# TensorE's program for layer 2 of a two-layer graph-attention kernel, written out for eight passes instead of looped

## The chip, the cores and the metric

The kernel runs on one core of one Trainium2 chip. The metric is the device time of one execution in microseconds (us); a median over several executions is given.

## What is computed

Two graph-attention layers over 4096 nodes with 128 features, each behind a layer norm and a ReLU, each added to its input. `adj` is a 4096 x 4096 int32 matrix in which about one entry in 256 is 1. Layer 2 has two heads of 64 features:

```python
    h = jnp.maximum(_layernorm(x, axis=-1), 0.0)
    x = x + _L0_gnn_ref(h, inlayer2, adj, W, b, w1, b1, w2, b2)      # layer 1
    h = jnp.maximum(_layernorm(x, axis=-1), 0.0)
    x = x + _L1_gnn_ref(h, adj, W1, b1, W2, b2, W3, b3, a)           # layer 2
    ...
    # _L1_gnn_ref, s1 and s2 being two projections of h per head:
    e = jax.nn.leaky_relu(s1[:, None, :] + s2[None, :, :], ALPHA)
    e = jnp.where(adj[:, :, None] == 1, e, NEG)
    att = jax.nn.softmax(e, axis=1)
    h_prime = jnp.einsum('ijh,jhc->ihc', att, W3h)
```

Exp of a leaky ReLU of a sum is one of two products, according to the sign of the sum. So the kernel needs no 4096 x 4096 exponentials: for each target row it sums weighted values over the neighbours with a positive sum and, apart from these, over those with a negative sum, and puts the two sums together with two factors.

## The kernel before

The five engines run programs of their own and meet at semaphores. The code calls the layers `L0` and `L1`; here they are layer 1 and layer 2.

**Layer 2 is done in eight passes**, numbered p = 0 to 7. A pass is one block of 1024 target rows (`WB`; `NW` = 4 blocks b) and one head `hh`: pass 2b is block b with head 0, pass 2b + 1 the same block with head 1. A pass goes over the 4096 source nodes in `NG` = 8 units g of 512. In each unit

- ScalarE writes signs (+1 or -1) of the logits, four tiles of 128 x 1024 (L257, `scalar_signs1`). In most passes two of the 32 tiles are left to VectorE (`vector_sign1`, L359);
- VectorE turns a megabyte of raw `adj` into bytes (L343), ands it with the signs (L370, which gives the positive mask) and takes an xor (L374, the negative mask); the xor's semaphore, `mask_ready`, releases TensorE;
- TensorE multiplies the two masks with the values (`tensor_unit1`): 8 target tiles `k` x 4 source tiles x 2 masks = 64 matmuls of 128 x 130 (L394). In unit 0 a matmul with `vmean` (L389) opens each of the eight PSUM banks.

The masks lie in a ring of four units, so VectorE can be up to some units ahead of TensorE, not more. At the end of a pass all eight banks are read out in two halves of four. ScalarE takes the low part of a half (L476, `scalar_low1`) when TensorE's last unit has done those four tiles, then VectorE adds the high part (L488, `vector_high1`), which raises `banks_free` for the four banks; TensorE waits for that before it opens them in the next pass. ScalarE does its two reads between signs of unit 1 of the next pass, VectorE its two behind unit 0 of the next pass. Some more VectorE steps on the result (L497 to L516) lie in units 1 to 4, and the next pass's L481 in between.

All engines' programs for layer 2 have the shape of pass 0, a loop over b = 1 to 3 with passes 2b - 1 and 2b in its body, and pass 7. SyncE loads `adj` and rows of logits in a loop over b of its own. For TensorE the shape is in `tensor_core1`, the function of the change. Layer 1's `tensor_core` has a loop, too, over seven blocks with 8 units of 32 matmuls (L429) in its body.

Of the kernel before, what the change touches and what calls it, by code (L numbers as in the profile page):

```python
# [22 lines left out]
NW = N // WB  # L23
KW = WB // P
G = 4
NG = T // G
# [22 lines left out]
def gat_program(nc, x_d, adjT_d, adj_d, x2T_d, W_d, b_d, w12_d, b12_d,  # L49
                W1_d, W2_d, W3T_d, pb1_d, pb2_d, pb3_d, a_d, out_d):  # L50
    ctx = ExitStack()
    with ctx:
# [135 lines left out]
        def xy5(L):  # L188

            H, Wd = L["H"], L["Wd"]  # L190
            return xy[:, 0:T * H * 4 * Wd].rearrange("p (t h k r w) -> p t h k r w", h=H, k=2, r=2, w=Wd)
# [85 lines left out]
        def mask1(g, kind):  # L277

            return mask[:, g % RING, 2 * kind:2 * kind + 2, :].rearrange("p h i -> p (h i)")
# [97 lines left out]
        def tensor_unit1(pe, p, hh, g, first):  # L377
            v = xy5(L1)
            if first:
                pe.wait_ge(L1["xy_ready"], g + 1)  # L380
            pe.wait_ge(L1["mask_ready"], NG * p + g + 1)
            pe.sem_inc(L1["pe_begun"], 1)
            for k in range(KW):
                if g == 0 and not first and k % 4 == 0:

                    pe.wait_ge(L1["banks_free"], KW * p - KW + k + 4)
                    pe.sem_inc(L1["pe_begun"], 1)
                if g == 0:
                    nc.tensor.matmul(bank[k][:, 0:130], tiny[0:1, :], vmean[0:1, hh, :, :], start=True, stop=False,  # L389
                                     skip_group_check=True)  # L390
                for j in range(G):
                    c = slice(j * WB + k * P, j * WB + (k + 1) * P)
                    for kind in range(2):
                        mm = nc.tensor.matmul(bank[k][:, 130 * kind:130 * kind + 130], mask1(g, kind)[:, c],  # L394
                                              v[:, G * g + j, hh, kind, :, :], start=False,
                                              stop=g == NG - 1 and j == G - 1, skip_group_check=True)
                if g == NG - 1:
                    mm.then_inc(L1["tiles_done"], 1)
            if g < NG - 1:
                mm.then_inc(L1["mask_used"], 1)  # L400

        def tensor_core1(pe):
            for g in range(NG):
                tensor_unit1(pe, 0, 0, g, True)
            with pe.Fori(1, NW) as b:
                for g in range(NG):
                    tensor_unit1(pe, 2 * b - 1, 1, g, False)
                for g in range(NG):
                    tensor_unit1(pe, 2 * b, 0, g, False)
            for g in range(NG):  # L410
                tensor_unit1(pe, 2 * NW - 1, 1, g, False)

        def tensor_unit(pe, L, b, g, first):
            v = xy5(L)
# [931 lines left out]
        def _(pe):  # L1346
# [94 lines left out]
            def factored1():  # L1441
                tensor_vsum(pe, L1, range(T)).then_inc(L1["vsum_mm"], 1)
                pe.wait_ge(L1["vsum_ready"], 1)
                tensor_core1(pe)
# [40 lines left out]
```

## Time and profile before

| what | value |
|---|---|
| median of 3 runs (lowest to highest) | 621.66 us (621.27 to 622.69) |
| the profiled execution: its own time | 619.66 us |
| its span, first to last instruction | 617.9 us |
| TensorE (PE) busy | 557.6 us, 90% of the span |
| VectorE (DVE) busy | 545.7 us, 88% |
| ScalarE (ACT) busy | 467.6 us, 76% |
| mean granted TensorE clock | 0.951 |

Busy shares are means over the whole span. Where an engine is idle, the profile names what ended the idle time in front of an instruction ("<- DVE mask L374"); "issue" is idle time for which it shows no releaser. The granted clock is 1.00 at TensorE's upper level (2.4 GHz) and 0.50 at its lower one (1.2 GHz).

### The profile page before, as it was taken

The page shows a single profiled execution, that of the slowest core. Times are in us where ns is not written, and L with a number is a line of the kernel's source. Part 1 is how long each engine was busy: PE and PEld are TensorE (multiplying, and loading weights), DVE is VectorE, ACT ScalarE, POOL GpSimd, SP SyncE. Part 2 cuts the span into 40 slices and gives each one's busy share as a digit, 9 for nine tenths or more (in the row PEclk, how much of TensorE's full clock was granted, in tenths as well). Part 3 has the DMA queues.
Part 4 walks back from the last instruction along what each step waited for, and adds up shares of the span by engine and source line. Part 5 has one row for each costly group of instructions (what it writes and reads, how often), then busy time and mean ns, then how long its engine had stood idle before and what let it go on. Part 6 is the DMA issues. An engine that isn't in the chain of part 4 may idle for free.

```text
span 617.9 us, 16612 instructions
## 1 busy us (share of the span) xinstructions
PE 557.6 (90%) x6535; PEld 500.9 (81%) x6535; DVE 545.7 (88%) x974; ACT 467.6 (76%) x625; POOL 22.2 (4%) x20
## 2 busy tenths in 40 slices
PE   4979999999999999997549899998899969999994
PEld 4648888888888888887538788897798968989994
DVE  3599998989899999958899999998997989879893
ACT  0579995959596776913487889898987989589860
POOL 1200001010010101010000000000000000000000
PEclk9989999999999999999667899999799986999998
DMA  8876398989898888950488877949786587852000
GB/s 271 294 256 211 107 344 286 304 279 315 280 302 280 300 281 273 329 203 3 128 315 304 311 268 242 337 165 342 258 274 239 181 319 248 294 178 82 3 19 21
DMA packets 64185, 145.92 MB, mean 236 GB/s; under 512 B 5568, under 2 KB 13440, under 8 KB 64128
## 3 DMA queue, kind: packets, MB, share of 16 engines
q1 hardware_dynamic: 59392, 142.72, 68.1%
q10 hardware_dynamic: 4736, 2.36, 1.4%
q8 instruction: 46, 0.75, 0.5%
q14 instruction: 11, 0.09, 0.0%
HBM read 142.94 MB, written 2.13 MB: 235 GB/s over the span
## 4 chain that ended last, share of the span: by engine, by line
PE 69%; DVE 18%; issue 9%; ACT 1%; DMA 1%; DVEq 0%; SPq 0%; ACTq 0%
PE banks L429 37%; PE banks L394 26%; DVE mask L370 3%; DVE mask L374 3%; PE banks L1363 2%; DVE f1bc L343 1%; DVE featT L343 1%; DVE comb_fix L497 1%; PE banks L1368 1%; DMA featT<-in_inlayer2T 1%; PE banks L389 1%; ACT sign L257 1%; PE banks L772 1%; DVE tb L742 1%; DVE xy L750 1%
## 5 line engine op out<-in xcount | busy, mean ns | idle before, releaser
L394 PE MATMUL banks<-xy,mask 128*128 128x130 f16 x4096 | 261.1, 224 | 9.1 <-DVE mask L374 6.2
L394 PEld LDWEIGHTS banks<-xy,mask 128*128 128x128 fp8e4 x4096 | 245.7, 99 | 17.1 <-issue 11.7
L257 ACT ACTIVATE sign<-edge,nfc 128x1024 int8<-128x1024 f32 x237 | 248.4, 1135 | 0.0
L429 PE MATMUL banks<-xy,mask 128*128 128x258 f16 x2048 | 232.2, 274 | 4.6 <-DVE mask L321 4.3
L429 PEld LDWEIGHTS banks<-xy,mask 128*128 128x128 fp8e4 x2048 | 200.0, 98 | 35.8 <-issue 5.2
L233 ACT ACTIVATE sign<-f1bc,nfc 128x512 int8 (+1 forms) x256 | 160.6, 719 | 0.1
L303 DVE TENSOR_SCALAR edge<-raw 128x2048 int8<-128x2048 int32 x64 | 77.9, 1220 | 0.0
L458 ACT ACTIVATE tb<-banks,uvcur 128x258 f32<-128x258 f32 x32 | 15.1, 473 | 57.5 <-PE banks L429 57.5
L313 DVE TENSOR_TENSOR mask<-edge,sign 128x512 int32<-128x512 int32 x64 | 43.5, 680 | 1.9 <-ACT sign L233 0.8
L321 DVE TENSOR_TENSOR mask<-edge,mask 128x512 int32<-128x512 int32 x64 | 43.8, 684 | 0.1
L370 DVE TENSOR_TENSOR mask<-f1bc,sign 128x1024 int32<-128x1024 int32 x32 | 38.8, 1212 | 1.8 <-ACT sign L257 1.8
L370 DVE TENSOR_TENSOR mask<-featT,sign 128x1024 int32<-128x1024 int32 x32 | 39.0, 1219 | 0.7 <-PE banks L394 0.7
L374 DVE TENSOR_TENSOR mask<-featT,mask 128x1024 int32<-128x1024 int32 x32 | 39.0, 1220 | 0.2
L374 DVE TENSOR_TENSOR mask<-f1bc,mask 128x1024 int32<-128x1024 int32 x32 | 39.1, 1220 | 0.1
L343 DVE TENSOR_SCALAR f1bc<-raw 128x2048 int8<-128x2048 int32 x32 | 38.8, 1222 | 0.1
L343 DVE TENSOR_SCALAR featT<-raw 128x2048 int8<-128x2048 int32 x32 | 38.7, 1221 | 0.0
L476 ACT ACTIVATE tb<-banks 128x520 f32<-128x520 f32 x16 | 9.7, 603 | 35.8 <-PE banks L394 35.2
L389 PE MATMUL banks<-vmean,tiny 1*128 1x130 f16 x64 | 15.6, 243 | 20.2 <-issue 9.8
L488 DVE TENSOR_TENSOR acc<-banks,tb 128x520 f32<-128x520 f32 x16 | 11.1, 698 | 23.6 <-ACT tb L476 23.6
L616 POOL TENSOR_TENSOR rstd<-vare,mhalf 128x4 f32<-128x4 f32 (+1 forms) x12 | 21.4, 1786 | 264.3 <-DVE vare L599 264.3
L389 PEld LDWEIGHTS banks<-vmean,tiny 1*128 1x128 bf16 x64 | 6.0, 93 | 29.0 <-issue 24.7
L533 DVE SCALAR_TENSOR_TENSOR acc<-banks,uvcur,tb 128x258 f32<-128x258 f32 x32 | 15.3, 484 | 14.3 <-ACT tb L458 14.2
(126 smaller groups left out, 330.5 us busy)
## 6 DMA issues: line engine op xcount, KB each, us to landing
raw<-in_adjT SPq DMA_DIRECT2D x128, 1024.0 KB, 5.6
edge<-f_rows SPq DMA_DIRECT2D x8, 512.0 KB, 6.9
x<-in_x ACTq DMA_DIRECT2D x4, 512.0 KB, 11.5
featT<-in_inlayer2T SPq DMA_DIRECT2D x4, 512.0 KB, 9.2
result<-x SPq DMA_DIRECT2D x3, 512.0 KB, 3.6
result<-x SPq DMA_DIRECT2D x2, 256.0 KB, 2.6
mask<-in_W ACTq DMA_DIRECT2D x2, 64.0 KB, 7.4
mask<-in_W SPq DMA_DIRECT2D x1, 64.0 KB, 2.7
```

Source lines behind the costliest of these rows:

```text
L233: last = nc.scalar.activation(sign_of(L0, g, 0)[:, j * IB:(j + 1) * IB], f1bc0[:, bass.ds(b * IB, IB)], ACT.Sign, bias=nfc[:, G * g + j, 1 ...
L257: last = nc.scalar.activation(sign1(g)[:, j * WB:(j + 1) * WB], f1row[:, hh, :], ACT.Sign, bias=nfc[:, G * g + j, 2 + hh:3 + hh], scale=-1.0)
L303: nc.vector.tensor_scalar(edge[:, g % RING, :], raw[:, g % RAW, :], 0.0, ONE8, ALU.is_gt, ALU.mult).then_inc(L["edge_done"], 1)
L313: last = nc.vector.tensor_tensor(words(mask_of(L, g, 0, hh)), words(edge[:, g % RING, :]), words(sign_of(L, g, hh)), ALU.bitwise_and)
L321: last = nc.vector.tensor_tensor(words(mask_of(L, g, 1, hh)), words(edge[:, g % RING, :]), words(mask_of(L, g, 0, hh)), ALU.bitwise_xor)
L343: nc.vector.tensor_scalar(edges1(s // 2)[:, (s % 2) * 2 * WB:(s % 2 + 1) * 2 * WB], raw[:, s % RAW, :], 1.0, ONE8, ALU.is_equal, ALU.mult) ...
L370: nc.vector.tensor_tensor(words(mask1(g, 0)), words(edges1(g)), words(sign1(g)), ALU.bitwise_and).then_inc(L1["pos_done"], 1)
L374: nc.vector.tensor_tensor(words(mask1(g, 1)), words(edges1(g)), words(mask1(g, 0)), ALU.bitwise_xor).then_inc(L1["mask_ready"], 1)
L389: nc.tensor.matmul(bank[k][:, 0:130], tiny[0:1, :], vmean[0:1, hh, :, :], start=True, stop=False, skip_group_check=True)
L394: mm = nc.tensor.matmul(bank[k][:, 130 * kind:130 * kind + 130], mask1(g, kind)[:, c], v[:, G * g + j, hh, kind, :, :], start=False, stop= ...
L429: mm = nc.tensor.matmul(sums(L, k, 0)[kind], mask_of(L, g, kind, 0)[:, c], v[:, t, 0, kind, :, :], start=begin, stop=end)
L616: nc.gpsimd.tensor_tensor(rstd[:, at:at + tiles], vare[:, at:at + tiles], mhalf[:, at:at + tiles], ALU.pow).then_inc(L["rstd_done"], 1)
```

## The change

The loop in `tensor_core1` goes away. A Python loop writes the eight passes out one behind the other, so that the pass number is a constant in every wait; the units, their order and what they wait for stay the same. No other engine's program is touched.

```diff
         def tensor_core1(pe):
-            for g in range(NG):
-                tensor_unit1(pe, 0, 0, g, True)
-            with pe.Fori(1, NW) as b:
+            for p in range(2 * NW):
                 for g in range(NG):
-                    tensor_unit1(pe, 2 * b - 1, 1, g, False)
-                for g in range(NG):
-                    tensor_unit1(pe, 2 * b, 0, g, False)
-            for g in range(NG):
-                tensor_unit1(pe, 2 * NW - 1, 1, g, False)
+                    tensor_unit1(pe, p, p % 2, g, p == 0)
```

TensorE's order before, where the loop ends its body: the last unit of pass 2b, the count and the jump, and behind them pass 7. After each of the first two times through, the jump goes back to the body's first rows instead, which are the start of pass 2b + 1.

```order
L381 REGISTER_ALU
L394 MATMUL banks<-xy,mask 128x130 [waits mask_ready1]
L394 MATMUL banks<-xy,mask 128x130 x63
L405 REGISTER_ALU
L405 COMPARE_AND_BRANCH
L389 MATMUL banks<-vmean,tiny 128x130 [waits mask_ready1,banks_free1]
L394 MATMUL banks<-xy,mask 128x130 x8
```

TensorE's order now, between the last unit of a pass and the next pass:

```order
L394 MATMUL banks<-xy,mask 128x130 [waits mask_ready1]
L394 MATMUL banks<-xy,mask 128x130 x63
L389 MATMUL banks<-vmean,tiny 128x130 [waits mask_ready1,banks_free1]
L394 MATMUL banks<-xy,mask 128x130 x8
L389 MATMUL banks<-vmean,tiny 128x130
```

The count, the jump and the register arithmetic in front of each unit (L381) are gone; the matmuls and the semaphores they wait for stand as they stood, and passes 3 to 6 now have rows of their own.

## Rows read from the trace of the kernel before

**Rows 1.** The page: busy time, span's share, instructions; the chain that ended last.

```profile
PE 557.6 (90%) x6535; PEld 500.9 (81%) x6535; DVE 545.7 (88%) x974; ACT 467.6 (76%) x625; POOL 22.2 (4%) x20
...
PE 69%; DVE 18%; issue 9%; ACT 1%; DMA 1%; DVEq 0%; SPq 0%; ACTq 0%
```

**Rows 2.** Timeline, TensorE, layer 2: start, length, instruction [idle before <- releaser].

```profile
362.19 0.21 PE L389 MATMUL banks<-vmean,tiny 1*128 1x130 f16 x1 [0.40 <-DVE acc L488]
...
396.98 0.21 PE L389 MATMUL banks<-vmean,tiny 1*128 1x130 f16 x1 [1.10 <-DVE acc L488]
...
422.54 7.53 PE L394 MATMUL banks<-xy,mask 128*128 128x130 f16 x128 [0.22 <-DVE mask L374]
434.67 0.26 PE L389 MATMUL banks<-vmean,tiny 1*128 1x130 f16 x1 [4.60 <-issue]
...
468.62 0.23 PE L389 MATMUL banks<-vmean,tiny 1*128 1x130 f16 x1
...
508.04 0.27 PE L389 MATMUL banks<-vmean,tiny 1*128 1x130 f16 x1 [5.17 <-issue]
...
544.17 0.23 PE L389 MATMUL banks<-vmean,tiny 1*128 1x130 f16 x1
...
578.35 0.23 PE L389 MATMUL banks<-vmean,tiny 1*128 1x130 f16 x1
...
583.58 26.45 PE L394 MATMUL banks<-xy,mask 128*128 128x130 f16 x456
```

**Rows 3.** DMA queue of instructions: 397 to 430, 430 to 435, 503 to 508.2 us, 80 to 280.

```profile
q8 instruction: 4, 0.07, 0.8%
...
q8 instruction: 2, 0.03, 2.5%
...
q8 instruction: 2, 0.03, 3.0%
...
q8 instruction: 2, 0.03, 0.1%
```

**Rows 4.** Timeline, TensorE, layer 1: its whole loop.

```profile
72.11 207.73 PE L429 MATMUL banks<-xy,mask 128*128 128x258 f16 x1856
```

**Rows 5.** Stretches: passes 1 and 2; behind each stall. PEclk is the granted clock.

```profile
core 0: us, PE busy (x) PEld busy (x) DVE busy (x) ACT busy (x) POOL busy (x), PEclk, DMA share, GB/s
362.20:430.10 67.90, 64.43 (x1040) 60.45 (x1040) 66.08 (x80) 64.39 (x64) 0.00 (x0) 1.00 0.79 274
434.70:440.80 6.10, 6.10 (x47) 4.45 (x47) 6.10 (x14) 6.10 (x7) 0.00 (x0) 0.51 0.63 191
508.00:518.00 10.00, 9.96 (x78) 7.67 (x79) 9.30 (x18) 10.00 (x11) 0.00 (x0) 0.50 0.79 243
```

**Rows 6.** Timeline, VectorE, at the ends of passes 1 to 5.

```profile
396.15 1.29 DVE L488 TENSOR_TENSOR acc<-banks,tb 128x520 f32<-128x520 f32 x2
397.68 1.23 DVE L370 TENSOR_TENSOR mask<-f1bc,sign 128x1024 int32<-128x1024 int32 x1 [0.24 <-ACT sign L257]
...
428.96 0.70 DVE L488 TENSOR_TENSOR acc<-banks,tb 128x520 f32<-128x520 f32 x1 [0.45 <-ACT tb L476]
430.81 0.70 DVE L488 TENSOR_TENSOR acc<-banks,tb 128x520 f32<-128x520 f32 x1 [1.14 <-ACT tb L476]
431.77 1.23 DVE L370 TENSOR_TENSOR mask<-f1bc,sign 128x1024 int32<-128x1024 int32 x1 [0.27 <-ACT sign L257]
...
458.67 1.22 DVE L374 TENSOR_TENSOR mask<-featT,mask 128x1024 int32<-128x1024 int32 x1
...
467.64 0.70 DVE L488 TENSOR_TENSOR acc<-banks,tb 128x520 f32<-128x520 f32 x1 [3.14 <-ACT tb L476]
...
470.48 1.23 DVE L370 TENSOR_TENSOR mask<-f1bc,sign 128x1024 int32<-128x1024 int32 x1 [0.35 <-ACT sign L257]
...
501.76 0.70 DVE L488 TENSOR_TENSOR acc<-banks,tb 128x520 f32<-128x520 f32 x1 [0.45 <-ACT tb L476]
...
546.03 1.23 DVE L370 TENSOR_TENSOR mask<-f1bc,sign 128x1024 int32<-128x1024 int32 x1 [0.35 <-ACT sign L257]
```

**Rows 7.** Timeline, ScalarE, end of pass 3.

```profile
466.94 0.60 ACT L476 ACTIVATE tb<-banks 128x520 f32<-128x520 f32 x1 [6.09 <-PE banks L394]
```

## The prediction, made before the changed kernel ran

> **What bounds the kernel now.** I began with the page. TensorE and VectorE are both busy for close to nine tenths of the span, and in the chain that ended last TensorE has 69%, VectorE 18% and "issue" 9% [rows 1]. So the two run close together, and there is a share of the end in which an engine waited for nothing that the profile can name. The change touches TensorE in layer 2 alone, so I read next the timeline of TensorE there, and in it the first instruction of each pass, L389 [rows 2].
>
> The reader is to see which passes start late. Pass 1 starts at 362.19 after an idle 0.40 us, pass 2 at 396.98 after 1.10, both for VectorE's read-out of the banks. Passes 4, 6 and 7 start at 468.62, 544.17 and 578.35 with no idle time at all. Only passes 3 and 5 start behind a hole that has no releaser, of 4.60 and 5.17 us. These two are the ones that the loop's jump goes back to: passes 1 and 7 have the same head and the same wait for banks, but are reached by running on, into the loop and out of it. So it is the jump back and not the pass that costs.
>
> Was TensorE's work ready in these holes? For pass 3 it was. VectorE's first L488 began at 428.96 and took 0.70, so four banks were free at 429.66; TensorE's last matmuls of pass 2 ended at 422.54 + 7.53 = 430.07; the second half was free at 430.81 + 0.70 = 431.51 [rows 2, 6], before TensorE would come to bank 4. Pass 3 could have started at about 430.1.
>
> What TensorE waits for is its program. The queue that fetches instructions moves 4 packets in the 33 us of pass 2, one in about 8 us, but 2 packets in the 5 us around each hole [rows 3]. Layer 1 is the counter-example: its loop has 7 times 256 matmuls (1856 in the row, 64 of them ahead of the loop) and the row runs through without a break [rows 4], and in 200 us only 2 such packets came [rows 3]. A body of 256 matmuls is not fetched again; one of 2 x 520 is.
>
> The holes have a second cost. The granted clock is 1.00 in passes 1 and 2, but 0.51 in 434.7 to 440.8 and 0.50 in 508 to 518 [rows 5]: TensorE comes out of each idle stretch at its lower level. Pass 7 shows what an unhindered pass takes: 583.58 + 26.45 - 578.35 = 31.68 us. Pass 3 took 468.62 - 434.67 = 33.95 and pass 5 544.17 - 508.04 = 36.13 [rows 2], so 2.27 and 4.45 more.
>
> **The change, part by part.** It removes two jumps back that miss (the third runs on into pass 7 and costs nothing now [rows 2]), and the register arithmetic at the units; the latter stands between matmuls that follow one another without a gap in pass 7 and in passes 1 and 2 alike, so I take 0 for it. It adds 4 passes of 1040 instructions (520 matmuls with their weight loads) to the program's length, but the number executed is the same; packets to be fetched are the same or fewer. Straight code that is fetched under full DMA load is in the trace: passes 1 and 2, at a DMA share of 0.79, ran at clock 1.00, with no "issue" at a pass start [rows 2, 5]. I take 0 for this, too; its cover is the time a packet's instructions take, about 8 us.
>
> TensorE alone would gain 4.60 + 5.17 + 2.27 + 4.45 = 16.5 us. That is the upper bound, since VectorE was not idle in all this time. What VectorE and ScalarE allow has to be followed through a pass.
>
> Pass 3: VectorE worked on behind its L370 at 431.77, first because its own program let it, and had its next idle time in front of the L488 at 467.64, 3.14 us of it [rows 6]. So it was free at 464.50 (I take 464.45, since its instructions overlap by a little), and 464.45 is the earliest its read-out can be. Are the others in time for that? The mask of unit 7 was there at 458.67 + 1.22 = 459.9 [rows 6]. TensorE, which by then would be a fraction of a us behind each mask, needs half of a unit of 7.53 / 2 = 3.8 us for the first four tiles, so is there at about 462.2; ScalarE was free at 466.94 - 6.09 = 460.85 and needs 0.60 [rows 2, 7]: 462.8. So VectorE is last, by 1.6 us, as it is at the end of pass 1, where the two L488 stand at 396.15 back to back without idle time. From there to the next L370 took 397.68 - 396.15 = 1.53 [rows 6]. After: 464.45 + 1.53 = 465.98 in place of 470.48, a gain of 4.50 us.
>
> Pass 4: from L370 to the L488 at its end took 501.76 - 470.48 = 31.28, the same as in pass 2 (428.96 - 397.68 = 31.28) [rows 6]. The 4.50 stays: L488 at 497.26.
>
> Pass 5 repeats pass 3: from the L488 at the end of pass 2 to VectorE's earliest at the end of pass 3 are 464.45 - 428.96 = 35.49. After: 497.26 + 35.49 = 532.75, the next L370 at 534.28 in place of 546.03 [rows 6]. The gain is 11.75 us.
>
> Passes 6 and 7 have no hole before or after, and their chain starts from that L370, so 11.75 us reach the end. TensorE's remaining 4.75 turn into short waits for masks in passes 3 and 5, like those of pass 4: there it took 508.04 - 5.17 - 468.62 = 34.25 us against the 31.68 of pass 7 [rows 2]. SyncE's loads follow VectorE's pace and then have to be as quick as in passes 1 and 2, where no engine waited for them.
>
> The profiled execution took 619.66 us, 2.0 less than the median of the runs; 619.66 - 11.75 = 607.9, and at the median 621.66 - 11.75 = 609.9.
>
> A rule of the Trainium skill speaks for a much smaller effect: "Advanced Engine Details and Errata", section "Control Flow Timing", has about 51 ns for a jump and 108 ns for a compare and jump. By it the change would be worth an estimated 2 x 0.11 = 0.2 us; the trace has 4.60 and 5.17 in these places.
>
> **The rivals.** First, ScalarE joins later than I worked out. At the ends of passes 2 and 4 VectorE idles 0.45 + 1.14 + 0.27 = 1.86 us for ScalarE's reads and signs [rows 6]. If it does so at the ends of passes 3 and 5 as well, the gain is 11.75 - 2 x 1.86 = 8.0, time 613.6. Against it: the 1.6 us by which ScalarE is early.
>
> Second, TensorE's whole gain gets through: 621.66 - 16.5 = 605.2. VectorE's unbroken work through pass 3 speaks against it.
>
> Third, the change does nothing to the holes: they belong to the place in the program (a queue's or a bank's turn at passes 3 and 5), or the code is fetched late there anyway. Time 621.5, the same as before. The unbroken starts of passes 1 and 7 speak against it, and for it only that "issue" names no cause. The skill's prices above would give the same time.
>
> Fourth, slower: written-out code comes late under the DMA load throughout. Passes 3 to 7 need about 20 packets (4 a pass [rows 3]); from 11.75 / 20 = 0.6 us of lateness for each on, the gain is gone, and at 1 us each the time is 609.9 + 20 = 630. For it: a hole shows that a fetch asked for late can take up to 5 us. Against it: passes 1 and 2 and pass 7, at one packet in 8 us, show none of it. The Trainium skill, "Runtime: NRT & Kernel Launch", section "Instruction fetch mechanics", says that refilling in sequence is mostly hidden and that a jump out of what is held breaks it; on passes 1 and 2 the trace agrees, with no hole at the start of pass 2 but the 1.10 for VectorE.
>
> **How the numbers follow.** The forecast gets 0.72, the first rival 0.13, the second 0.07, the third 0.05, the fourth 0.03. The forecast's own range is 608 to 612, from the spread of the runs shown and a fraction of a us at each of three pass ends. With the first rival and the near part of the second the range is 606 to 614.5. A measurement of this kernel tells a change of about 0.2%, or 1.2 us; faster than that: 0.92, within it 0.05, slower 0.03.
>
> **What would show it.** Passes 3 and 5 start with idle times under 1.2 us, none of them "issue"; the granted clock is 1.00 from pass 1 to pass 7; the fetch queue has no 5 us with 2 packets beside a hole and fewer packets in all. VectorE's L488 at the ends of passes 3 and 5 stand back to back; starts of passes 3, 5 and 7 move from 434.67, 508.04 and 578.35 to about 430.1, 498.4 and 566.6. TensorE waits for L374 in passes 3 and 5. The prediction is wrong if the holes stay, if holes come elsewhere in the written-out passes, or if VectorE waits for ScalarE or for loads at the new pace.

## The result, and the profile after

| what | before | written out |
|---|---|---|
| first measurement, median (4 runs each) | 621.46 us | 606.73 us |
| ratio, 95% interval | | 0.9767 (0.9735 to 0.98) |
| second measurement, median (11 and 6 runs) | 619.96 us | 606.74 us |
| ratio, 95% interval | | 0.9783 (0.9749 to 0.9817) |
| profiled execution: its own time, span | 619.66, 617.9 us | 606.11, 604.3 us |
| start of pass 1 to start of pass 7, from the trace | 216.16 us | 204.43 us |

The change makes the kernel 2.2 to 2.3% faster. Forecast were 609.9 us and a range of 606 to 614.5; the time lies in the range, near its low end, and below the 608 to 612 us that the prediction gave as the forecast's own range.

Line numbers above L400 are now lower by 6, since the function is shorter by six lines: L482 is the L488 of before, L470 its L476.

First the page of the written-out program, busy times, the queue of instructions and the chain that ended last (beside [rows 1]).

```profile
PE 547.1 (91%) x6535; PEld 492.5 (81%) x6535; DVE 545.1 (90%) x974; ACT 468.2 (77%) x625; POOL 22.3 (4%) x20
...
q8 instruction: 42, 0.69, 0.5%
...
PE 58%; DVE 23%; issue 12%; ACT 1%; DVEq 1%; ACTq 0%
```

TensorE is busy for 10.5 us less with the same 6535 matmuls, at a mean granted clock of 0.973 in place of 0.951. In the chain TensorE has 58% in place of 69 and VectorE 23 in place of 18. "issue" has 12% in place of 9, but as the next rows show, none of it is a hole of TensorE at the start of passes 1 to 7 any more.

The first instruction of each pass on TensorE (beside [rows 2]):

```profile
360.37 0.21 PE L389 MATMUL banks<-vmean,tiny 1*128 1x130 f16 x1 [0.40 <-DVE acc L482]
...
395.18 0.21 PE L389 MATMUL banks<-vmean,tiny 1*128 1x130 f16 x1 [1.10 <-DVE acc L482]
...
428.20 0.23 PE L389 MATMUL banks<-vmean,tiny 1*128 1x130 f16 x1
...
463.48 0.21 PE L389 MATMUL banks<-vmean,tiny 1*128 1x130 f16 x1 [1.10 <-DVE acc L482]
...
496.50 0.23 PE L389 MATMUL banks<-vmean,tiny 1*128 1x130 f16 x1
...
531.78 0.21 PE L389 MATMUL banks<-vmean,tiny 1*128 1x130 f16 x1 [1.10 <-DVE acc L482]
...
564.80 0.23 PE L389 MATMUL banks<-vmean,tiny 1*128 1x130 f16 x1
```

Passes 3 and 5 (428.20 and 496.50) follow on without idle time where there were 4.60 and 5.17 us. Passes 4 and 6 now wait 1.10 us for VectorE's read-out, as pass 2 does. From pass 1 to pass 7 are 564.80 - 360.37 = 204.43 us, where it was 578.35 - 362.19 = 216.16.

The stretch from pass 1 to pass 7 (columns as in [rows 5]):

```profile
360.40:564.80 204.40, 193.12 (x3120) 181.42 (x3121) 197.67 (x240) 194.08 (x192) 0.00 (x0) 1.00 0.71 251
```

The granted clock is 1.00 throughout, and VectorE is busy for 197.67 of 204.40 us, ScalarE for 194.08 and TensorE for 193.12. What VectorE does at the ends of passes 3 and 5 (beside [rows 6]):

```profile
462.63 1.30 DVE L482 TENSOR_TENSOR acc<-banks,tb 128x520 f32<-128x520 f32 x2
464.17 1.23 DVE L370 TENSOR_TENSOR mask<-f1bc,sign 128x1024 int32<-128x1024 int32 x1 [0.24 <-ACT sign L257]
...
530.93 1.31 DVE L482 TENSOR_TENSOR acc<-banks,tb 128x520 f32<-128x520 f32 x2
532.47 1.23 DVE L370 TENSOR_TENSOR mask<-f1bc,sign 128x1024 int32<-128x1024 int32 x1 [0.23 <-ACT sign L257]
```

The two reads stand back to back. Everything lies 1.82 us earlier here, from the start of pass 0 on (319.40 against 321.22; pass 1 at 360.37 against 362.19). That comes from ahead of layer 2, where the two programs do not differ; it is taken up again behind the experiments. With these 1.82 added the reads begin at 464.45 and the next L370 at 465.99 and 534.29; the prediction had 464.45, 465.98 and 534.28. At the end of pass 3 ScalarE was done with the first half at 461.23, 1.40 us ahead of VectorE's read (the prediction had 1.6), but with the second half, which the prediction did not check, only at 463.01, some 0.2 us ahead of VectorE's second read.

### The profile page after: what moved, and what is told of

It reads as the page before. It is cut to its first block, busy times and chain, and to the rows that moved or that the text cites. A ratio compares the mean times of both kernels' runs of the same rounds, so it can differ in the third digit from the quotient of the medians.

```text
span 604.3 us, 16551 instructions
## 1 busy us (share of the span) xinstructions
PE 547.1 (91%) x6535; PEld 492.5 (81%) x6535; DVE 545.1 (90%) x974; ACT 468.2 (77%) x625; POOL 22.3 (4%) x20
## 4 chain that ended last, share of the span: by engine, by line
PE 58%; DVE 23%; issue 12%; ACT 1%; DVEq 1%; ACTq 0%
PE banks L423 38%; PE banks L394 18%; DVE mask L374 5%; DVE mask L370 5%; DVE f1bc L343 2%; DVE comb_fix L491 2%; DVE featT L343 1%; ACT sign L257 1%; DVE x L510 1%; PE banks L766 1%; DVE comb_fix L502 1%; DVE tb L736 1%; DVE xy L744 1%; DVE edge L303 1%; PE banks L389 0%
## 5 line engine op out<-in xcount | busy, mean ns | idle before, releaser
L394 PE MATMUL banks<-xy,mask 128*128 128x130 f16 x4096 | 254.2, 221 | 12.8 <-DVE mask L374 8.0
L394 PEld LDWEIGHTS banks<-xy,mask 128*128 128x128 fp8e4 x4096 | 239.0, 97 | 21.0 <-issue 16.4
L423 PEld LDWEIGHTS banks<-xy,mask 128*128 128x128 fp8e4 x2048 | 199.5, 98 | 36.2 <-issue 5.9
L370 DVE TENSOR_TENSOR mask<-f1bc,sign 128x1024 int32<-128x1024 int32 x32 | 38.9, 1216 | 1.5 <-ACT sign L257 1.5
L370 DVE TENSOR_TENSOR mask<-featT,sign 128x1024 int32<-128x1024 int32 x32 | 39.3, 1227 | 0.0
L470 ACT ACTIVATE tb<-banks 128x520 f32<-128x520 f32 x16 | 9.7, 604 | 23.8 <-PE banks L394 23.3
L389 PE MATMUL banks<-vmean,tiny 1*128 1x130 f16 x64 | 14.7, 230 | 12.9 <-DVE vmean L783 9.2
L482 DVE TENSOR_TENSOR acc<-banks,tb 128x520 f32<-128x520 f32 x16 | 10.9, 701 | 13.3 <-ACT tb L470 13.3
L389 PEld LDWEIGHTS banks<-vmean,tiny 1*128 1x128 bf16 x64 | 5.8, 91 | 20.5 <-issue 14.7
```

The costliest lines, as they stand in the source:

```text
L370: nc.vector.tensor_tensor(words(mask1(g, 0)), words(edges1(g)), words(sign1(g)), ALU.bitwise_and).then_inc(L1["pos_done"], 1)
L423: mm = nc.tensor.matmul(sums(L, k, 0)[kind], mask_of(L, g, kind, 0)[:, c], v[:, t, 0, kind, :, :], start=begin, stop=end)
```

## The experiments

Three theories were open. **Size:** a jump back costs a refetch only if the loop's body is too long for what TensorE keeps of its program. **Jump:** any jump back costs some 5 us here. **Place:** passes 3 and 5 stall for something else. The lengths of bodies below count a matmul as two instructions (weight load and multiply), with the waits and the register arithmetic; they are counted from the code: 2120 in the loop of before, some 540 in layer 1's.

**One pass in the body.**

```diff
-            with pe.Fori(1, NW) as b:
-                for g in range(NG):
-                    tensor_unit1(pe, 2 * b - 1, 1, g, False)
+            with pe.Fori(1, 2 * NW - 1) as p:
                 for g in range(NG):
-                    tensor_unit1(pe, 2 * b, 0, g, False)
+                    tensor_unit1(pe, p, 1, g, False)
```

> TensorE's loop stays, but with one pass in its body instead of two: six times round, five jumps back, at the starts of passes 2 to 6. The head is fixed in it, so passes 2, 4 and 6 multiply with the values of head 1; the work, the waits and the sizes are the same. Size theory (a body is fetched again only if TensorE's instruction store can't hold it; 1040 instructions for matmuls and weight loads, some 1060 in all, fit): no hole at any pass start, time as with the written-out program, 606 to 609 us. Jump theory (every jump back costs some 5 us under this DMA load): five holes of 4 to 5 us, passes at the low clock behind each, time at or above the 621 us of before, up to 640.

The head is fixed in this body, so its result is not the reference's; the number and the sizes of the matmuls are the same. Measured: 607.59 us against 619.71 for the kernel before beside it, ratio 0.9815 (0.9795 to 0.9835). The body has some 1060 instructions, and the jump is taken five times. Pass starts 3, 4 and 7 of this kernel, and its queue of instructions (L486 is the L488 of before):

```profile
428.54 0.23 PE L389 MATMUL banks<-vmean,tiny 1*128 1x130 f16 x1
...
463.81 0.21 PE L389 MATMUL banks<-vmean,tiny 1*128 1x130 f16 x1 [1.10 <-DVE acc L486]
...
565.11 0.23 PE L389 MATMUL banks<-vmean,tiny 1*128 1x130 f16 x1
```

```profile
q8 instruction: 21, 0.34, 0.2%
```

Pass 3 starts behind a jump without idle time, and from pass 1, at 360.73, to pass 7 are 204.38 us, the written-out program's time. The queue fetched 21 packets in place of 46 before and 42 in the written-out program; between 430 and 565 us it moved none here and 16 in the written-out program. So the jump itself costs nothing that can be seen. The Trainium skill's "Advanced Engine Details and Errata", section "Control Flow Timing", has some 0.1 us for a compare and jump; so small a price is neither shown nor excluded by this trace, and the 4.60 and 5.17 us of before are not of its size. The jump theory is out.

**One jump back.**

```diff
-            with pe.Fori(1, NW) as b:
+            with pe.Fori(1, NW - 1) as b:
...
-            for g in range(NG):
-                tensor_unit1(pe, 2 * NW - 1, 1, g, False)
+            for p in range(2 * NW - 3, 2 * NW):
+                for g in range(NG):
+                    tensor_unit1(pe, p, p % 2, g, False)
```

> The two-pass body, but only twice round (passes 1 to 4); passes 5 to 7 are written out. The result is the reference's. One jump back is left, at the start of pass 3. Size and jump theory alike: a hole of about 4.6 us at pass 3, none at pass 5; by the chain of the prediction that hole alone is worth 4.5 us, so about 611 us. Place theory (passes 3 and 5 stall for something else): both holes stay, 621 us.

Measured: 613.67 us against 619.71, ratio 0.9902 (0.9884 to 0.992). Starts of passes 3, 4, 5 and 7 on TensorE, and two stretches behind the hole:

```profile
434.46 0.26 PE L389 MATMUL banks<-vmean,tiny 1*128 1x130 f16 x1 [5.12 <-issue]
...
471.04 0.23 PE L389 MATMUL banks<-vmean,tiny 1*128 1x130 f16 x1
...
505.22 0.23 PE L389 MATMUL banks<-vmean,tiny 1*128 1x130 f16 x1
...
573.50 0.23 PE L389 MATMUL banks<-vmean,tiny 1*128 1x130 f16 x1
```

```profile
434.50:445.00 10.50, 10.50 (x83) 8.18 (x84) 9.86 (x18) 10.50 (x11) 0.00 (x0) 0.50 0.78 247
445.00:446.50 1.50, 1.50 (x17) 1.50 (x15) 1.50 (x3) 1.50 (x2) 0.00 (x0) 0.50 0.96 391
```

The hole stays where the jump is and goes where it is not, so the place theory is out. But the one hole is dearer than the 4.5 us that were expected: pass 1 (361.46) to pass 7 took 212.04 us, 7.61 more than written out. The rows show where the rest went. The low clock lasted for at least the 12 us to 446.5, and pass 3 took 471.04 - 434.46 = 36.58 us; in the trace of before it took 33.95. With 2.63 us for that and 0.52 for the longer hole on top of 4.50 the sum is 7.65. Why the low clock lasted longer here is not known.

**Shorter bodies of two passes.** In passes 1 to 6 the negative mask's matmuls of the last 1, 2, 3 or 4 target tiles are left out in units 1 to 7 (`thin` = 7, 6, 5, 4 in the loop's calls), so their results are not the reference's:

```diff
-                    for kind in range(2):
+                    for kind in range(1 if g > 0 and k >= thin else 2):
```

> The loop of before with two passes, but in passes 1 to 6 the negative mask's matmuls of the last target tile are left out in units 1 to 7: 28 matmuls fewer a pass, 5% of them, so 2008 instructions in the body in place of 2120 (a matmul counted as two). The Trainium skill's page Runtime: NRT & Kernel Launch, section Instruction fetch mechanics, gives TensorE's instruction store as 2048 instructions. Size theory with that figure as the limit: no holes at passes 3 and 5, time about 605 to 608 us. Size theory with a lower limit (or with code that runs ahead taking part of the room): holes stay or shrink, 612 to 622 us. Jump theory: both holes as before, about 619 to 621 us.

> As the kernel with 2008 instructions in the body, but the negative mask's matmuls of the last two target tiles are left out in units 1 to 7 of passes 1 to 6: 1896 instructions in the body. At 2008 the holes were 3.37 and 3.20 us, at 2120 they were 4.60 and 5.17. If the store's oldest part is overwritten by code that is fetched ahead (the store holds 2048, less what has been fetched past the loop's end), the hole shrinks with the body and is gone or under 1.5 us at 1896; time about 605 to 609 us. If the limit is far below (three quarters of the store or less), holes stay near 3 us, time 609 to 613.

> The loop of before with the negative mask's matmuls of tiles 5 to 7 left out in units 1 to 7 of passes 1 to 6: 1784 instructions in the body. At 1896 the holes were 4.07 and 4.40 us, at 1672 there were none and the fetch queue moved 24 packets in place of 43. If the store keeps 1792 instructions (2048 less one block of 256) and the body's place among the blocks doesn't matter: no holes, 24 packets or so, time about 604. If a body that starts within a block needs one block more: holes of 3 to 4.5 us, 42 packets or so, time 606 to 609.

> The same with the last four target tiles: the negative mask's matmuls of tiles 4 to 7 are left out in units 1 to 7 of passes 1 to 6; 1672 instructions in the body, a fifth of TensorE's work in these passes is gone. By the store theory no hole from fetching is left at passes 3 and 5 (TensorE may wait there for VectorE's read-out, up to 2 us, as it does at passes 2 and 4, since it has less to do); time 603 to 608 us. If holes depend on the jump's length in another way, 3 us are left.

Measured, one execution each: 611.97, 608.63, 604.38 and 602.29 us. Starts of passes 3 and 5 at 2008, 1896, 1784 and 1672 instructions, in this order:

```profile
431.56 0.21 PE L389 MATMUL banks<-vmean,tiny 1*128 1x130 f16 x1 [3.37 <-issue]
...
502.64 0.21 PE L389 MATMUL banks<-vmean,tiny 1*128 1x130 f16 x1 [3.20 <-issue]
```

```profile
432.12 0.21 PE L389 MATMUL banks<-vmean,tiny 1*128 1x130 f16 x1 [4.07 <-issue]
...
501.06 0.21 PE L389 MATMUL banks<-vmean,tiny 1*128 1x130 f16 x1 [4.40 <-issue]
```

```profile
429.21 0.21 PE L389 MATMUL banks<-vmean,tiny 1*128 1x130 f16 x1 [0.61 <-DVE acc L488]
...
496.14 0.21 PE L389 MATMUL banks<-vmean,tiny 1*128 1x130 f16 x1 [0.61 <-DVE acc L488]
```

```profile
427.87 0.21 PE L389 MATMUL banks<-vmean,tiny 1*128 1x130 f16 x1 [1.07 <-DVE acc L488]
...
494.56 0.21 PE L389 MATMUL banks<-vmean,tiny 1*128 1x130 f16 x1 [1.07 <-DVE acc L488]
```

The packets of the queue, at 1896, 1784 and 2120 (the kernel with half loads, below, which has before's body):

```profile
q8 instruction: 43, 0.70, 0.5%
```

```profile
q8 instruction: 24, 0.39, 0.3%
```

```profile
q8 instruction: 46, 0.75, 0.5%
```

There is an edge between 1784 and 1896 instructions. Below it the hole and nearly half of the packets are gone together, and what is left is the wait for VectorE. Above it the body is fetched again, even at 1896. That TensorE has fewer matmuls in these bodies is not the reason, since the body of one pass has all of them and no hole either. The expectation that the hole shrinks with the body, to nothing at 1896, was wrong: 4.07 and 4.40 us there are more than 3.37 and 3.20 at 2008. In the Trainium skill, "Runtime: NRT & Kernel Launch", section "Instruction fetch mechanics", TensorE's store has 2048 instructions, and a jump stalls if its target lies outside a window of two pages of 256. The first figure fits these runs only roughly, as an upper bound, since 1896 and 2008 instructions were fetched again. The second they contradict for TensorE, since bodies of some 540 and 1060, and of 1672 and 1784 instructions all jumped back without a hole.

**Is the fetch slow because the DMA engines are full?**

```diff
-            sp.dma_start(raw[:, s % RAW, :].rearrange("p (t i) -> p t i", t=2),
-                         adjT_t[:, 2 * s:2 * s + 2, bass.ds(b * WB, WB)]).then_inc(L1["adj_in"][s % RAW], 16)
+            sp.dma_start(raw[:, s % RAW, 0:WB], adjT_t[:, 2 * s, bass.ds(b * WB, WB)]).then_inc(L1["adj_in"][s % RAW], 16)
```

> The kernel of before with its loop, but in layer 2 SyncE loads only the first half of each piece of adj, 0.5 MB in place of 1 MB; VectorE works on what lies in the other half. If the length of a hole is set by the fetch having to share the DMA engines with the loads: holes of 4.6 and 5.2 us shrink to 2 to 3 us, time 612 to 617 us. If it is a fixed cost of the refill: holes of 4.5 to 5 us as before, time 619 to 622 us.

Then, besides, `ROWS_AT = (4, 12)` to `(8, 12)`:

> The kernel with its loop and half loads (half of each piece of adj is left out, holes of 5.22 and 5.04 us), and besides, the load of the next row of logits is moved from behind piece 4 of adj to behind piece 8, so that it no longer falls into the hole. If that load's 0.5 MB was what the fetch queued behind: holes of 2 to 3 us, time 613 to 617. If the refill's cost is its own: holes of 4.5 to 5.3 us, time 619 to 622 us.

Measured: 621.89 and 619.78 us, one execution each, and holes of 5.22 and 5.04, then 4.96 and 4.51 us. Half of `adj` is not loaded in either kernel, so their results are not the reference's. (For the 5.22 the profile names VectorE's xor, L373 there. It is the mask of unit 1 that ended then; that of unit 0, for which the first matmul waits, was there 8 us before.) The stretches of the two holes in the second kernel,

```profile
429.40:434.30 4.90, 0.00 (x1) 0.00 (x0) 3.89 (x4) 4.86 (x6) 0.00 (x0) 0.95 0.31 100
504.00:508.50 4.50, 0.04 (x1) 0.00 (x0) 3.45 (x4) 4.42 (x5) 0.00 (x0) 1.00 0.34 104
```

and the same of the kernel before, where they are:

```profile
430.10:434.70 4.60, 0.03 (x1) 0.06 (x1) 3.62 (x4) 4.60 (x5) 0.00 (x0) 0.91 0.89 322
502.90:508.00 5.10, 0.00 (x0) 0.00 (x0) 4.12 (x5) 5.10 (x6) 0.00 (x0) 0.76 0.81 296
```

The DMA share is the last column but one. At 0.31 and 0.34 the hole is as long as at 0.89 and 0.81. So the cost doesn't come from sharing the DMA engines with the loads.

**Can the written-out program be made quicker?** VectorE being the busiest engine, one edit took a tile of signs from it, one filled its gap between the two reads, one did both.

```diff
-VECTOR_SIGNS = (5, 7)
+VECTOR_SIGNS = (7,)
```

> The written-out program, and VectorE makes one tile of signs a pass instead of two in passes 1 to 6 (unit 7; unit 5's goes to ScalarE). If VectorE is what sets the pace of the written-out passes, as the prediction's chain has it: 0.66 us less of its work a pass, up to 6 x 0.66 = 4 us, ScalarE's 1.04 us more a pass fitting into its wait of 1.55 us; time 603 to 606 us where the written-out program has about 607. If TensorE still sets the pace: no change, 607. If ScalarE becomes the bound: up to 6 x 0.4 us lost, 607 to 609.

```diff
...
             for half in range(2):
+                if half == 1:
+                    between()
...
-                        if edges and hh == 1 and g > 0:
+                        if edges and hh == 1 and g > 1:
...
+                            if m == 0 and edges and hh == 1:
+                                step(dve, p - 1, *before, lambda: vector_edge1(dve, b + 1, 1, False))
...
```

> The written-out program, and one conversion of adj (L343, 1.14 us) moves from unit 1 of passes 1, 3 and 5 into VectorE's gap of 1.14 us between its two reads of the banks. If VectorE sets the pace: about 1 us at each of three pass starts, 604 to 606 us where the written-out program has about 607. If TensorE or ScalarE sets it: 607.

> Both edits together. If VectorE sets the pace and ScalarE has 0.5 us a pass left: the gains add up to at most 7 us, 600 to 604 us. ScalarE's own work would then be some 33.4 us a pass (31 signs at 1.04, two reads at 0.5) against about 34.1 a pass now, so it caps the gain at about 6 x 0.7 = 4 us: 603 us at the likeliest.

Measured: 607.93, 607.23 and 608.36 us against 618.36 for the kernel before, ratios 0.9816 (0.9776 to 0.9856), 0.98 (0.9761 to 0.984) and 0.9819 (0.978 to 0.9859). From pass 1 to pass 7 they took 205.79, 204.37 and 205.97 us, against 204.43 written out: the first and the third are slower there by 1.4 to 1.5 us, the second is the same. Stretch of the first, and a row of the waits of the first, of the second and of the written-out program from 357 to 560 us (total, times, longest):

```profile
360.40:560.00 199.60, 186.53 (x3019) 175.45 (x3017) 190.35 (x229) 194.86 (x193) 0.00 (x0) 1.00 0.73 257
```

```profile
DVE mask L370 <- ACT sign L257: 6.6, 14, 0.7
```

```profile
DVE mask L370 <- ACT sign L257: 2.9, 8, 0.5
```

```profile
DVE mask L370 <- ACT sign L257: 1.5, 6, 0.3
```

In the first, the time that VectorE got went into waits for ScalarE's signs, 6.6 in place of 1.5 us, and with one tile more a pass ScalarE is busy for 194.86 of 199.60 us and is now the busiest engine. In the second, VectorE's waits for ScalarE's reads fell from 3.7 to 0.9 us; half of that went into waits for signs, and the pass starts did not move. So VectorE is not the only engine that sets the pace. Nor is TensorE without a part in it: with the negative mask's matmuls left out, the bodies of 1784 and 1672 took 200.51 and 199.79 us from pass 1 to pass 7, some 4 us less, at 16 and 22% fewer matmuls. At the ends of passes 2, 4 and 6 of the written-out program VectorE still waits for ScalarE's reads, and these wait for TensorE's last unit. None of these edits beats the written-out program.

**How large is the gain?**

> The written-out program once more, beside the kernel before on one chip, in more runs. From the start of pass 1 to the start of pass 7 its trace took 204.43 us in place of 216.16, which is 11.73 less; the first measurement, with four runs each, had medians 14.73 apart, and 1.82 us of the two profiled spans' difference lay ahead of pass 1, where the two programs are the same. If the layer-2 part is all that the change does: a difference of the medians of 11 to 12.5 us, ratio 0.980 to 0.982. If the written-out program is also quicker ahead of it: 13.5 to 15 us, ratio 0.976 to 0.978.

Measured: 606.74 against 619.96 us, which is 13.2 us and between the two expectations, ratio 0.9783 (0.9749 to 0.9817). The six runs of the written-out program lie from 605.98 to 607.34, the eleven of before from 617.66 to 623.35; and from pass 1 to pass 7 this trace took 565.08 - 360.71 = 204.37 us, as the first did (204.43).

Part of the gain lies ahead of layer 2. Layer 1's loop in the first trace of the written-out program (beside [rows 4], where it starts at 72.11):

```profile
70.18 207.73 PE L423 MATMUL banks<-xy,mask 128*128 128x258 f16 x1856
```

The profiled executions of before and after are 619.66 - 606.11 = 13.55 us apart, which is 11.73 from pass 1 to pass 7 and 1.82 before pass 0. The other traces show the same: this row starts at 70.94 to 72.88 us in the eight kernels whose loop has two passes in its body, and at 69.71 to 70.67 in the six without such a loop (passes written out, or one pass in the body). The means are 1.3 us apart, though up to there all these programs do the same. What makes the difference is open.

## Why the prediction was right, and which terms were off

- **Two holes, at the jumps back, for TensorE's program:** right. They go when the jump goes (one jump) and when the body is short enough (one pass, 1784, 1672), and the packets go with them.
- **Pass 3 could start at about 430.1:** right. At 428.20, and 1.82 earlier throughout, it follows on.
- **VectorE's read is last at the ends of passes 3 and 5; 4.50 us gained behind pass 3 and 11.75 behind pass 5:** right to 0.02 us between these two traces (216.16 - 204.43 = 11.73 to the start of pass 7). That it is so close is in part luck, since another execution of before could have lost more in pass 3, as below. The first rival, ScalarE later, did not come; nor did the second, TensorE's full 16.5 us.
- **Straight code under DMA load at no cost:** right; from pass 1 to pass 7 no "issue" in front of a pass, clock 1.00, and 42 packets in all in place of 46.
- **"VectorE and ScalarE" as what limits the gain:** right as a chain of distances read from the trace, but the reading that VectorE is the one bound behind it does not hold: the edits that eased VectorE gained nothing, and bodies with fewer matmuls did. The distances held because nothing in VectorE's or ScalarE's programs changed.
- **What was too small: 609.9 us is about 3 us above the measured time.** The second rival's 605.2 us is nearer to it, but not for the second rival's reason, since from pass 1 to pass 7 the trace gained 11.73 us and not 16.5. The forecast had 11.75 us of gain, and the medians lay 14.7 and, in the second measurement, 13.2 apart. Two terms can make up the rest.
  - *What lies ahead of layer 2*, which the prediction left out as the programs are the same there: 1.82 us between the two profiled executions, 1.3 us in the mean of all traces, cause open.
  - *What the low clock costs in pass 3*, 2.27 us in the prediction. It was read from one execution, in which TensorE was back at the upper level within some 6 us. With a full program and a hole ahead, the passes of these traces took 33.95 and 36.13 (before), 36.58 (one jump), 35.51 and 35.64 (half loads), 35.43 and 35.76 us (half loads, row moved): 33.95 is the lowest of seven. With half loads the time from pass 1 to pass 7 was 217.74 and 216.97 us, where before took 216.16; against these the written-out program's 204.43 is a gain of 13.3 and 12.5 us in place of 11.7.

  With 1.3 us from the first term, 11.7 to 13.3 from pass 1 to pass 7 make an estimated 13.0 to 14.6 in all. This is an estimate from traces of single executions, and how much of the 3 us belongs to which term was not measured. That the eleven times of before spread over 5.7 us and the six of the written-out program over 1.4 fits a cost of the holes that changes from one execution to the next.

## What to carry to other kernels

On TensorE a loop cost nothing visible as long as its body was not fetched again, here up to at least 1784 instructions with a matmul counted as two. With a longer body, here from 1896 on, every jump back cost a hole of 3.2 to 5.2 us and a stretch at the low clock. Look for it as idle time with "issue" at a loop's head together with a count of instruction packets that grows with the turns. Write such a loop out, or make its body shorter: from pass 1 to pass 7 the former took 204.43 us here and the body of one pass, which fixes the head, 204.38.

## What the runs showed of the hardware that was not expected

- The hole does not depend on the load of the DMA engines: 4.60 and 5.17 us at a share of 0.89 and 0.81, 4.96 and 4.51 at 0.31 and 0.34.
- Its length does not fall steadily with the body: 3.37 and 3.20 us at 2008, 4.07 and 4.40 at 1896, one execution each, then none at 1784. What sets it between these is open.
- The time at the low clock behind holes of similar length differs from one execution to another: behind pass 3's jump TensorE was slow for some 6 us in the trace of before and for over 12 in that with one jump.
